# A selective-scan fusion kernel: another order of the work ahead of its scan loop

**Trace summary.** One profiled execution on the slowest core, in us unless ns is written; L12 is line 12 of the kernel. 1 busy time (PEld: TensorE's weight loads), 2 busy tenths in 40 slices (PEclk: granted clock), 3 DMA queues, 4 the chain that ended last, 5 costly groups with the idle time before them and its releaser, 6 DMA issues.

```text
span 3274.0 us, 43108 instructions
## 1 busy us (share of the span) xinstructions
PE 3001.9 (92%) x10860; PEld 1864.0 (57%) x10860; DVE 2757.9 (84%) x2074; ACT 2253.9 (69%) x5728; POOL 2762.5 (84%) x1184
## 2 busy tenths in 40 slices
PE   6899999999999999999999999999999986399998
PEld 4555555555555565555565555555555543266665
DVE  1999999999999999999999999999999997722222
ACT  4778787787777777777777777777777765322222
POOL 3999999999999999999999999999999995433332
PEclk7999899999999999999999999999999999599999
DMA  5233333333333333333333333333333334211111
GB/s 173 104 121 130 130 130 130 130 123 125 117 126 130 130 129 130 121 114 124 118 119 127 129 130 130 130 130 127 130 122 130 122 119 126 16 54 56 55 55 44
DMA packets 72340, 375.24 MB, mean 115 GB/s; under 512 B 17738, under 2 KB 42884, under 8 KB 55492
## 3 DMA queue, kind: packets, MB, share of 16 engines
q1 hardware_dynamic: 63684, 351.30, 31.3%
q0 software_dynamic: 8512, 22.46, 2.4%
HBM read 343.01 MB, written 30.71 MB: 114 GB/s over the span
## 4 chain that ended last, share of the span: by engine, by line
PE 39%; DVE 33%; issue 14%; ACT 11%; POOL 2%; DVEq 1%; DMA 0%; ACTq 0%; SPq 0%; POOLq 0%
DVE da_ps L1096 21%; PE y_ps L941 10%; PE up_ps L1025 8%; PE misc L882 7%; ACT da_ps L772 6%; DVE dbu_s L1096 6%; PE y_ps L936 4%; DVE hc L1107 4%; PE dn_ps L1045 3%; PE misc L894 1%; PE misc L911 1%; POOL dbu_s L542 1%; PE y_ps L953 1%; PE at_ps L1036 1%; DVE is_tile L1181 1%
## 5 line engine op out<-in xcount | busy, mean ns | idle before, releaser
L542 POOL TENSOR_TENSOR dbu_s<-rows_bc,du 128x1644 f32<-128x1644 f32 x512 | 1726.8, 3387 | 34.9 <-POOL hp L554 27.0
L772 ACT ACTIVATE da_ps<-delta,a_neg 128x274 f32<-128x274 f32 x3072 | 1340.9, 479 | 399.3 <-DVE hc L1107 314.5
L1096 DVE TENSOR_TENSOR_SCAN da_ps<-da_ps,dbu_s 128x825 f32<-128x825 f32 x704 | 1314.0, 1866 | 63.0 <-ACT da_ps L772 62.9
L941 PE MATMUL y_ps<-hc,ident 128*128 128x512 f32 (+1 forms) x2816 | 1165.1, 544 | 66.5 <-DVE hc L1107 66.5
L941 PEld LDWEIGHTS y_ps<-hc,ident 128*128 128x128 f32 x2816 | 535.4, 200 | 561.8 <-issue 416.8
L1107 DVE TENSOR_TENSOR hc<-da_ps,rows_bc 128x822 f32<-128x822 f32 x704 | 713.9, 1014 | 75.0 <-PE y_ps L941 2.8
L1096 DVE TENSOR_TENSOR_SCAN dbu_s<-da_ps,dbu_s 128x825 f32<-128x825 f32 x320 | 597.2, 1866 | 12.8 <-ACT da_ps L772 12.8
L554 POOL TENSOR_TENSOR hp<-dbu_s,rows_bc 128x822 f32<-128x822 f32 x320 | 569.8, 1781 | 35.5 <-DVE dbu_s L1096 35.5
L936 PE MATMUL y_ps<-hp,ident 128*128 128x512 f32 (+1 forms) x1280 | 506.1, 518 | 0.0
L936 PEld LDWEIGHTS y_ps<-hp,ident 128*128 128x128 f32 x1280 | 250.4, 196 | 210.6 <-issue 167.4
L602 POOL DMA_INDIRECT out<-o_s,idx_u x76 | 75.0, 987 | 252.1 <-DVE o_s L1211 247.8
(11 more groups left out here) (149 smaller groups left out, 2845.4 us busy)
## 6 DMA issues: line engine op xcount, KB each, us to landing
rows_bc<-bc_rows SPq DMA_DIRECT2D x128, 2192.0 KB, 8.8
xt<-in_patches SPq DMA_DIRECT2D x32, 591.0 KB, 3.8
h<-h_s SPq DMA_DIRECT2D x32, 222.8 KB
xh<-h SPq DMA_DIRECT2D x32, 222.8 KB
rows_bc<-in_w SPq DMA_DIRECT2D x2, 3072.0 KB, 17.1
rows<-xh SPq DMA_DIRECT2D x32, 148.5 KB
rows<-xh SPq DMA_DIRECT2D x32, 147.0 KB
rows<-xh SPq DMA_DIRECT2D x32, 115.5 KB
```

Of the source, the lines that this page charges most:

```text
L542: gp.tensor_tensor(dbu_s[:, s:s + 2, :, 1:LP], b_all[k][:, n:n + 2, :].unsqueeze(2).to_broadcast([128, 2, J, L]), du[:, k, :, :].unsqueeze ...
L772: e = act.activation(da_ps[:, u % 2, LP * j + 1:LP * j + LP], delta[:, k, j, :], ACT.Exp, scale=a_neg[:, J * k + j, n:n + 1])
L941: mm = pe.matmul(y_ps[:, a:b], ident[:, :], hc[:, (dve_units(0, u) + 2 * ND * p) % RING, a:b], start=False, stop=last)
L1096: dve.tensor_tensor_scan(o, a, b, 0.0, ALU.mult, ALU.add).then_inc(scan_ok, 1)
```

**Starting point.**

- median of three timed runs: 3272.94 us (3269.07 to 3273.26)
- the profiled execution: 3275.79 us, of which span 3274.0 us
- busy share of the span: PE 92%, DVE 84%, POOL 84%, ACT 69%
- first instruction of the scan loop on VectorE: 71.86 us from the span's start
- last gate on VectorE, behind which the experts follow: 2761.2 us
- mean granted TensorE clock: 0.945

**Task.**

```python
tokens = einsum('bnk,dk->bnd', patches, w) + conv_b          # 16x16 patch embedding
h = concat([cls, tokens]) + pos_emb;  h = concat([h, txt])   # 274 x 192 per image
a = layernorm(h)                                             # "layer norm 1"
x_conv, z = split(a @ in_proj_w.T)                           # 384 channels each
u = silu(depthwise_conv3(x_conv) + conv_b)
for k in (forward, backward):                                # two directions
    dt_in, Bp, Cp = split(u_k @ xw_k.T)                      # 48 + 16 + 16
    delta = softplus(dt_in @ dtw_k + dtb_k);  A = -exp(A_logs_k)
    # scan over the 274 tokens, 384 channels x 16 states:
    h_t = h_{t-1} * exp(delta_t * A) + (delta_t * u_t) * B_t;   y_t = sum_n h_t * C_t + u_t * D
h = h + ((y_fwd + y_bwd) * z) @ out_proj_w.T
h = h + moe_top1(layernorm(h))                               # 8 experts, behind the loop
```

**Patch.** Batch 1's two `e` uses move from the end of `BEFORE` to the place between the `x` and the `dt` uses of batch 0; its `t` uses stay last. On ScalarE, the sigmoid now stands behind the last `x` instead of ahead of `dt`, with nothing between; batch 1's layer norm is cut in two: operations 0 to 4 follow its embedding, operations 5 to 12 follow the first softplus of batch 0; and `exps(0, 0)` with its waits moves ahead of the second `p` of the second direction.

```diff
+        FIRST = first_uses(0)
-        BEFORE = [(0, u) for u in first_uses(0)] + [(0, u) for u in FRONT] + [(1, u) for u in first_uses(1)]
+        BEFORE = [(0, u) for u in FIRST] + [(0, u) for u in FRONT if u[0] == "x"] + [(1, u) for u in FIRST if u[0] == "e"] \
+            + [(0, u) for u in FRONT if u[0] != "x"] + [(1, u) for u in FIRST if u[0] == "t"]
...
-                if kind == "dt":
+                if kind == "p" and j == 1 and k == 1:
+                    act.wait_ge(pads, 2)
+                    exps(0, 0)
+                take(c, c % 2, kind, j, k, b, b)
+                if kind == "x" and j == 2:
                     for step in range(4):
-                        sigmoid(0, step, c - 1)
-                take(c, c % 2, kind, j, k, b, b)
+                        sigmoid(0, step, c)
                 if kind == "p" and j == 2:
                     soft(0, k, 0)
                     soft(0, k, 1)
+                    if k == 0:
+                        norm1(1, 5, LN_OPS, before_number(1, "e", 1))
                 if kind == "e" and j == 1:
-                    norm1(b, 0, LN_OPS, c)
-            act.wait_ge(pads, 2)
-            exps(0, 0)
+                    norm1(b, 0, LN_OPS if b == 0 else 5, c)
```

**Forecast.** The first batch's start bound it: VectorE idled 48.28 us behind ScalarE's exponentials, queued behind batch 1. GpSimd starting 2.65 us earlier and losing 5.8 us of waits put the gate 10.55 earlier: 3272.94 - 10.55 = 3262.4 us, range 3257 to 3269.

**Effect.** Run time stayed within half a per cent, down by 0.35%.

The changed kernel has a median of 3260.37 us (seven runs, 3259.00 to 3268.22) against 3273.41 us of the kernel before (seven runs, 3269.07 to 3276.04). The ratio is 0.9965 with an interval of 0.9954 to 0.9977, that is 7.5 to 15 us less. The forecast was 3262.4 us, with a range of 3257 to 3269.

The account below looks back on a forecast made before the run.

Parts of the forecast that it names:

- The embedding fits into the hole: TensorE's idle 6.54 us ahead of `dt`: batch 1's two embedding tiles take about 4.6 us at full clock, ending near 40.1.
- The step on `dt` and `bc`: TensorE: both at full clock take 3.1 us, ending about 45.0 instead of 47.66; GpSimd's first `dbu_s` 2.65 us earlier.
- rival (1): TensorE's clock falls where it did: `dbu_s` 0.5 us later than before, gate gains 7.45, total 3265.5 us; chance 0.18.
- The first half of the norm: ScalarE, batch 1's layer norm: ends at 42.7, before `dt` is ready at 43.5, hidden with 0.8 us to spare.
- The second half: ScalarE, rest of batch 1's norm behind the first softplus: 2.7 us, 2.1 in the wait for `delta`, 0.6 late.
- The exponentials: ScalarE, first three exponentials: done at 54.8, five us ahead of `dbu_s`.
- rival (2): Loads share with transfers queued behind: B rows land up to 2.8 us later, gain 7.75, total 3265.2 us; chance 0.04.
- The 0.8 us of the first product: VectorE: scan ends at 61.7, C rows land at 62.55, taking back 0.8 us; VectorE runs 11.2 us early.
- The tight place at unit 4: VectorE, early in batch 0: GpSimd's `dbu_s` work reaches 70.4, VectorE comes at 71.2, leaving 0.8 us.
- Rival (3): Loop eats most: strict long, long, short batches lose 6.2 us, gain 4.3, total 3268.6 us; chance 0.12.
- Rival (4): Slower: every batch gets the long clock fall, costing 24 us, total 3286.6 us; chance 0.05.
- Rival (5): VectorE's 11.2 us arrive and two more batches are short (3.6 us), total 3258.1 us; chance 0.05.

Follow-up runs that it names:

- the delayed kernel: Changed kernel with VectorE's first wait replaced, so scans start only after the first product of batch 1's convolution, no instruction added; 3264.95 us, one profiled execution.
- the exponentials alone: Kernel before with only the first exponentials moved ahead of the second direction's second projection, batch 1's work left in place; 3275.44 us, ratio 1.0003.

**Why the prediction was right or wrong, point by point.**

**The front chain.** The embedding fits into the hole at full clock: it ends at 39.8, forecast 40.1. The step on `dt` and `bc` is where the profile differs. The prediction took 3.1 us, and a `dbu_s` 2.65 us earlier; the execution beside the result had 4.78 and 0.98, others 3.14. The clock's fall was not left in its place, as in rival (1): six of the nine executions of the new order above avoid it, as forecast, and in the three others, this profile among them, it is a third as long and comes later, here by 5.3 us. This term was 1.68 us too small here, which is the difference between the gate forecast at 146.05 and the 147.67 of this profile, as `dbu_s` is 1.63 late and the gate 1.62. That the other terms agree so well is in part luck: the convolutions began 1.16 us later than in the kernel before and took 1.33 less, and the forecast had both unchanged. Counted from their start, `dbu_s` gains 2.1 us here and 2.1 to 2.9 in all nine, around the 2.65 of the forecast. On the rule of the Trainium skill (TensorE: Matmul & The Clock Gate, section "Part 1: The HAM clock gate (the "warmup" mystery)") that recent activity lifts the clock, the trace agrees in part: the embedding ran at full clock, what followed the hole of 1.99 us did not always.

**ScalarE.** The first half of the norm ends at 42.25 with 2.04 us to spare, not 0.8, as it ends 0.45 earlier than forecast and `dt` comes 0.8 later. The second half ends behind the softplus at 54.0, and GpSimd's `delta` at 53.5: 0.5 late, forecast 0.6. The exponentials are done at 56.0, 5.4 us ahead of `dbu_s`, forecast five.

**The loads.** What is queued behind costs nothing, against rival (2): the B rows took 8.6 us again. The 0.8 us of the first product did not come. The C rows landed 13.7 us after their issue rather than 14.7, at 63.3, in time for the product at 63.49.

**VectorE and GpSimd.** GpSimd's 5.8 us of waits are gone to the last tenth, and it sets the gate, which the delayed kernel shows. VectorE waits 1.67 us at the gate, not 0.7; 0.8 of the difference is the C rows. It was starved by nothing between the first scan and that gate. The tight place at unit 4, with 0.8 us forecast, did not become a wait.

**The loop.** Rival (3) has some part in the profile beside the result: 18 of its 31 batch periods are above 84 us, of the kernel before 16 (the prediction's mean made it 18), of its own second profile 16 (loop 2603.0 us). The two that came more are worth 3.6 us between the two profiles of the changed kernel (2606.6 less 2603.0). The six other kernels of the new order with no added VectorE instruction have loops of 2602.7 to 2603.2 us; before has 2604.65, the exponentials alone 2605.55. Whether the new order shortens the loop by 2 us, or these few executions merely had other falls, stays open. The medians are 13.0 us apart (11.5 by the ratio), and 10.55 were forecast, all of it for the front. In the profiles the front gave 8.93 us in one execution of the changed kernel and 9.61 in the other, so that the median came so near the forecast is not shown to be the front's doing alone. Rival (4), slower through many more long batches, did not come. Rival (5) names a front gain of 11.2 us, which GpSimd doesn't allow. The 3286.6 us of rival (4) should read 3286.4 by its own terms; nothing hangs on it.

**What was not asked.** The prediction gives the exponentials' place no value of its own, and that held; it did not say either that they could have stayed where they were.

**What to carry to other kernels.**

Ahead of a long loop, look for what the first consumer does not need, and put it into the holes of what it does need; then ask which queue is late next, since the gain ends there: here at GpSimd, not at the VectorE that waited longest. An earlier start of the one engine whose wait is the longest can be worth nothing (8 us here) when what it needs next comes no earlier. Where one profile is compared with another, count from the start of a common stage: the front as a whole moved by up to 2.4 us between executions. After an edit ahead of a hardware loop, look at the waits that end in "issue" and at the packets of the instruction queue before judging anything else.

**What the runs showed of the hardware.**

- One VectorE instruction of 0.06 us ahead of the loop costs some 34 us of loop (2637.3 against 2603): 12 waits of 3.15 to 3.43 us, and 60 packets more on the instruction queue. The 24 products added on TensorE brought no such wait.
- A VectorE product of two SBUF operands takes 2.3 to 4.1 us beside GpSimd's products, mostly 4.1, while the loop's own of the same 128x822 size take 1.01. The Trainium skill (SBUF — State Buffer, section "SBUF: two separate sides") says that such a VectorE instruction and a GpSimd one that reads SBUF exclude each other for a whole instruction. The 4.1 us agree: 3.1 more than 1.01, and GpSimd's instruction beside it takes 3.4; GpSimd's next one took 2.73 in place of 1.93. No run has such a product without GpSimd beside it.
- The granted clock differs between executions of one kernel at the same place (4.78 and 3.14 us for the same twelve products, and the other way about in the convolutions, 10.51 and 11.98), so one profile does not give the price of a front.
